# Sentinel rows of all routing regions written whole, by eight 2.3 MB DMAs inside the first attention

### What does this kernel compute?

```python
x = L0_attn_x
x = _layernorm(x + _L0_attn_ref(x, L0_attn_w_qkv, L0_attn_w_out), axis=-1)         # causal, 16 heads of 8
x = _layernorm(x + _L0_ffn_ref(x, L0_ffn_gate_w, L0_ffn_expert_w), axis=-1)        # top-1 of 8 linear experts
x = _layernorm(x + _L1_attn_ref(x, ...), axis=-1)                                  # window 65 and 25 global keys
x = _layernorm(x + _L1_ffn_ref(x, ...), axis=-1)                                   # top-2 of 8, hidden 512
...
def _moe_forward(x, router_w, router_b, w1, b1, w2, b2, top_k=2):
    logits = jnp.einsum('bsd,de->bse', x, router_w) + router_b
    top_vals, top_idx = jax.lax.top_k(logits, top_k)
    keep = jax.nn.one_hot(top_idx, E, dtype=logits.dtype).sum(-2) > 0
    gating = jax.nn.softmax(jnp.where(keep, logits, NEG_INF), axis=-1)
    h = jax.nn.relu(jnp.einsum('td,edh->eth', xf, w1) + b1[:, None, :])
    y = jnp.einsum('eth,ehd->etd', h, w2) + b2[:, None, :]
    out = jnp.einsum('etd,te->td', y, gf)
```

### Which lines change?

The eight DMAs behind the counts go. In their place ScalarE issues eight large DMAs in the first attention, in iterations 0, 1, 14 and 15 at (j, u) = (1, 1) and (3, 1). Each writes one whole region: 9 blocks of 512 rows, 128 x 9 pieces of 2,080 bytes, 2,340 KB, the source being the same block of `pads` nine times. GpSimd waits for all of them before its first send of each pair of batches; SyncE's wait for the spare blocks is part of that. `plan_blocks` loses the operation that copied the counts.

```diff
             for c in range(first, last):
                 if c == 0:
+                    pool.wait_ge(T.filled, 16 * (E + 1))
                     pool.wait_ge(L.x_out, 2 * (pair - 2))
...
     dve.wait_ge(L.route, L.steps * B // 2)
-    dve.tensor_copy(Z.table[:, 2 * BLOCKS:2 * BLOCKS + E], Z.count[:, :]).then_inc(M.plan, 1)
-    dve.tensor_tensor(Z.used[:, :], Z.count[:, :], Z.region[:, :], ALU.subtract).then_inc(M.plan, 1)
+    dve.tensor_tensor(Z.used[:, :], Z.count[:, :], Z.region[:, :], ALU.subtract).then_inc(M.plan, 2)
...
-def pad_region(eng, M, Z, e):
-
-    row = eng.value_load(Z.table[0:1, 2 * BLOCKS + e:2 * BLOCKS + e + 1], min_val=0, max_val=XR_ROWS - BLOCK)
-    eng.dma_start(Z.xr[bass.ds(row, BLOCK), :].rearrange("(p a) c -> p (a c)", p=P),
-                  Z.pads[e * BLOCK:(e + 1) * BLOCK, :].rearrange("(p a) c -> p (a c)", p=P)).then_inc(M.pads_in, 16)
+def fill_region(eng, M, W, e):
+
+    own = [P, REGION // BLOCK, BLOCK // P * XW]
+    eng.dma_start(W.x_rows[e * REGION:(e + 1) * REGION, :].rearrange("(k p a) c -> p k (a c)", p=P, a=BLOCK // P),
+                  W.pads[e * BLOCK:(e + 1) * BLOCK, :].rearrange("(o p a) c -> p o (a c)", o=1, p=P).to_broadcast(own)
+                  ).then_inc(M.spare_in, 16)
...
-    sp.wait_ge(M.plan, 1)
-    for e in range(0, E, 2):
-        pad_region(sp, M, Z, e)
     sp.wait_ge(M.plan, PLAN)
     weights(0)
-    sp.wait_ge(M.pads_in, 16 * E)
     for q in range(RINGS):
         sp.wait_ge(sent[q], 128 * len(range(q, B // 2, RINGS)))
     tokens(0)
...
-    act.wait_ge(M.plan, 1)
-    for e in range(1, E, 2):
-        pad_region(act, M, Z, e)
     upper_tokens(0)
...
-            sp.wait_ge(F0.spare_in, 16)
             out = a["out"].rearrange("b (a p) d -> p (b a) d", p=P)
             dispatched_sp(sp, F1, Z, L1.sent, out)
...
             def beside_first(i, j, u):
+                if i in (0, 1, B - 2, B - 1) and j in (1, 3) and u == 1:
+                    fill_region(act, F0, V0, 2 * (0, 1, B - 2, B - 1).index(i) + j // 2)
                 if (i, j, u) == (B, 3, 2):
                     mixture.keep_tokens(0, 0)
```

More of the change, by code:

```diff
@@ L1418, in __init__ @@
         self.passed = passed
-        self.plan, self.pads_in = s("plan"), s("pads_in")
+        self.plan = s("plan")
         self.base = 8 * GROUPS
@@ L1865, in build @@
         T.parts_out = F0.w_out
+        T.filled = F0.spare_in
         V0.x_rows, V0.pads = T.xr, a["pads"]
@@ L1890, in build @@
         Z.expert, Z.begun, Z.spot = (sb(n, [P, BLOCKS]) for n in ("which", "begun", "spot"))
-        Z.table = sb("table", [P, 2 * BLOCKS + E], I32)
+        Z.table = sb("table", [P, 2 * BLOCKS], I32)
         Z.xr, Z.wb_dram, Z.pads = T.xr, a["wb"], a["pads"]
```

### Where does the old version spend its time?

The page is one execution under the profiler, slowest core; times in us unless marked ns, Lnnn a source line. Parts: engine busy times, 40 slices in busy tenths (PEclk is TensorE's granted clock), DMA queues, the critical chain, the costliest instruction groups (busy, mean ns, idle before and its releaser), DMA issues.

```text
span 1066.8 us, 26584 instructions
## 1 busy us (share of the span) xinstructions
PE 937.7 (88%) x7176; PEld 714.2 (67%) x7176; DVE 763.4 (72%) x3527; ACT 582.3 (55%) x1234; POOL 678.0 (64%) x1412
## 2 busy tenths in 40 slices
PE   2999999999988998899999999999998439999940
PEld 1677777777755554777777777777886328777830
DVE  3888888888855775867777887877653328888836
ACT  2567666666741343456655565556533127777724
POOL 4566666666651333567678888888756525777755
PEclk9999999999998999799999999999856559999975
DMA  7121212121131342111111111112100096778627
GB/s 190 28 54 27 51 26 51 26 51 27 43 119 62 119 159 102 43 28 43 32 31 38 38 39 38 39 43 54 36 13 15 30 284 202 241 237 253 215 76 201
DMA packets 60748, 90.70 MB, mean 85 GB/s; under 512 B 13304, under 2 KB 33912, under 8 KB 60480
## 3 DMA queue, kind: packets, MB, share of 16 engines
q1 hardware_dynamic: 50416, 75.70, 24.6%
q0 software_dynamic: 4992, 10.30, 2.8%
q10 hardware_dynamic: 5232, 3.42, 1.2%
HBM read 49.22 MB, written 24.77 MB: 69 GB/s over the span
## 4 chain that ended last, share of the span: by engine, by line
PE 75%; DVE 9%; issue 5%; ACT 3%; POOL 3%; DMA 2%; SPq 2%; DVEq 0%; ACTq 0%; POOLq 0%
PE bank L384 6%; PE bank L1322 5%; PE bank L195 5%; PE bank L416 4%; PE bank L444 4%; PE bank L393 4%; PE bank L1543 4%; PE bank L1544 4%; PE bank L1545 4%; PE bank L287 4%; PE bank L191 4%; PE bank L259 4%; PE bank L451 3%; PE bank L388 3%; PE bank L425 3%
## 5 line engine op out<-in xcount | busy, mean ns | idle before, releaser
L580 ACT ACTIVATE p<-bank 128x512 f32<-128x512 f32 (+2 forms) x384 | 215.4, 566 | 187.9 <-PE bank L416 99.5
L742 DVE CUSTOM_DVE_ANT_0 bank<-bank,band 128x160 f32<-128x160 f32 x512 | 156.4, 346 | 85.1 <-PE bank L384 80.2
L742 DVE CUSTOM_DVE_ANT_0 bank<-bank,causal 128x128 f32<-128x128 f32 (+1 forms) x512 | 169.7, 387 | 55.1 <-PE bank L388 39.9
L978 POOL TENSOR_SCALAR_AFFINE_SELECT p<-p 128x380 f32<-128x380 f32 (+1 forms) x256 | 147.4, 605 | 63.3 <-ACT p L580 62.1
L1721 POOL DMA_INDIRECT y_rows<-p,later x92 | 107.9, 1173 | 64.5 <-DVE p L1674 42.5
L742 DVE DVE_READ_ACCUMULATOR2_ANT nm<- 128x1 f32 x1024 | 144.7, 141 | 0.1
L959 POOL TENSOR_SCALAR_AFFINE_SELECT p<-p 128x256 f32<-128x256 f32 (+1 forms) x192 | 91.1, 486 | 67.3 <-ACT p L580 63.7
L384 PE MATMUL bank<-ks,qs 128*128 128x186 f32 x512 | 121.4, 322 | 2.2 <-DVE nm L750 2.0
L416 PE MATMUL bank<-qs,ks 128*128 128x160 f32 x512 | 105.8, 312 | 0.5 <-ACT p L580 0.5
L384 PEld LDWEIGHTS bank<-ks,qs 128*128 128x128 f32 x512 | 84.4, 207 | 29.3 <-issue 19.1
L416 PEld LDWEIGHTS bank<-qs,ks 128*128 128x128 f32 x512 | 81.3, 208 | 8.0 <-issue 0.6
(11 more groups left out here) (223 smaller groups left out, 2344.2 us busy)
## 6 DMA issues: line engine op xcount, KB each, us to landing
qs<-parts SPq DMA_DIRECT2D x46, 512.0 KB
qs<-qf SPq DMA_DIRECT2D x88, 128.0 KB
later<-xr SPq DMA_DIRECT2D x23, 260.0 KB
qs<-later SPq DMA_DIRECT2D x40, 128.0 KB
parts<-xs SPq DMA_DIRECT2D x8, 512.0 KB
p<-in_w SPq DMA_DIRECT2D x12, 256.0 KB
xin<-in_x SPq DMA_DIRECT2D x16, 128.0 KB, 2.2
parts<-later SPq DMA_DIRECT2D x4, 512.0 KB
```

What stands on the lines that cost most here:

```text
L580: act.activation(pb[:, :, :].rearrange("p u c -> p (u c)")[:, lo:lo + cols], bank[:, 0:cols], ACT.Exp, scale=SCALE).then_inc(L.exp_done, 1)
L742: return dve.tensor_tensor_reduce(at, at, mask, -1.0, -BIG, ALU.add, ALU.min, nm[:, item:item + 1])
L978: pool.affine_select(out=at, in_=at, compare_op=ALU.is_ge, fill=0.0, base=base, pattern=[[0, 4], [sign, hi - lo]], channel_multiplier=-sig ...
```

### How fast was the old version?

| what | before |
|---|---|
| median of 3 runs | 1061.52 us (1059.81 to 1072.76) |
| profiled execution's own time; its span | 1068.54 us; 1066.8 us |
| PE, DVE, ACT, POOL busy over the span | 88%, 72%, 55%, 64% |
| PE busy in 60 to 300 us (first attention) | 238.87 of 240 us, DMA share 0.16 |
| PE busy in 860 to 871 us | 0.51 of 11 us, granted clock 0.50, DMA share 0.78 |
| PE busy in 871 to 1040 us (the 23 blocks) | 152.06 of 169 us, granted clock 0.94, DMA share 0.67 |

### Faster or slower?

The kernel now needs 1.4% more time.

The kernel became slower: 1077.7 us median (1070.95 to 1085.53, 4 runs) against 1061.14 us (1059.81 to 1072.76, 4 runs), a ratio of 1.0141 with a 95% interval of 1.0083 to 1.0199, which is 9 to 21 us.

The account below looks back on a forecast made before the run. It took TensorE to bound the first attention and the blocks, with DMA waits between them. From 1061.5 us it took 3.2 gain, added 5 for late queries and 2 for ScalarE: 1065.3 us, predicted as 1065, range 1055 to 1080.

Parts of the forecast that it names:

- The gain at the start of the blocks: Between attention and blocks: without the sentinels, last send 1.3 us sooner and block 0 1.9 us, 3.2 us passed to the end.
- The DMA engines full for 11 us by each fill: First attention: each fill moves 2,340 KB in 11 us, two per iteration of 17.6 us, so the DMA engines are full.
- The queries' load later by 1 to 2 us: First attention: queries' load 1 to 2 us later in three or four iterations, costing 5 us in all.
- no slack: First attention: the queries' load has no slack even now, since TensorE already waits 0.32 us for it.
- The term for transfers that come late: First attention: the queries' load, 1 to 2 us later in three or four iterations, counted as 5 us.
- ScalarE held by its second fill: First attention: second fill of a pair may hold ScalarE's exponentials some 0.5 us each, six times; 2 us counted.
- The sum: Whole kernel: 1061.5 - 3.2 + 5 + 2 = 1065.3 us; within 2% had chance 0.88.
- fills that hold ScalarE: First attention: if every fill holds ScalarE for most of its length, over 1085 us; slower by over 2% had chance 0.10.

### Why was the prediction right in direction and in range, and small in size?

The main cause of the measured outcome: the eight fills (the DMAs of 2.3 MB in the first attention), each of which keeps the 16 DMA engines full for 9 to 13 us, delay the small transfers that the first attention passes through DMA in every step, above all the 8 KB of row maxima that its softmax subtracts, which are copied from one SBUF tile to another in each step. Such a row transfer lands in 1.95 us in the kernel before and in up to 6.9 us beside a fill; TensorE waits 7.7 us for it where it waited for nothing, its clock then falls to half (for 13.6 us in the last iterations, where it had been full), and the first attention ends 14.9 us later. With the dependence on those rows alone taken away, and all fills in place, it ended 4.1 to 4.3 us late instead of 14.9, its last iterations had no half clock, and the kernel took 1067.2 us (0.65% above the kernel before) instead of 1077.7 (1.41% above). What the remaining 4 us are made of is shown only in part: later loads of the queries.

- *The gain at the start of the blocks, forecast 3.2 us.* Right in its mechanism: the landing of the last send of rows fell by 1.75 us (forecast 1.3, for which no row was given) and that of the first block by 1.6 (forecast 1.9), and TensorE started 3.4 us sooner behind the last send. It was said to pass on to the end whole. In the two profiled executions 2.0 us did, probably because full clock came 8.5 us behind TensorE's first matmul instead of 5.5; over the traces of three kernels without the fills and five with them it is 2.6 us, and with the fills halved, where full clock came at 5.6 us, 3.1.
- *The DMA engines full for 11 us by each fill.* Right: the fills land in 9.3 to 12.6 us, median 10.7, and the DMA share beside them is 0.96 (289 to 300 us).
- *The queries' load later by 1 to 2 us in three or four iterations, 5 us in all.* This is the step that failed. The load was indeed late (up to 5.1 us instead of 3.4), but TensorE did not wait longer for it: 3.4 us against 4.8, and not at all behind a fill. That it had "no slack" was read from a single wait of 0.32 us, behind a load that took 3.0 to 3.4 us in the ramp instead of the 2.4 of the steady iterations. The prediction passed over the rows of maxima, presumably because no wait for them stood in the trace before. Their slack was finite, though: in the last iterations row transfers of 5.7, 5.3 and 5.5 us made TensorE wait 0.95, 1.19 and 1.56 us, so one may take an estimated 3.9 to 4.7 us, 2 to 2.4 times its own 1.95. The term for transfers that come late was 5 us; the first attention lost 14.9, the clock's part included.
- *ScalarE held by its second fill, 2 us.* Nothing of it: every issue took 0.58 to 0.72 us, and eight DMAs of 8 KB issued at the same places cost nothing (1060.85 us against 1061.91 for the kernel before beside it). The issue that was held for 8.82 us at the start of the kernel stood behind a DMA of another kind, issued less than 1 us before it: a load of 2 MB that the kernel takes 512 bytes at a time. The fills, issued 9 to 11 us apart, did not hold the next, nor did half fills as little as 3.3 us apart. What held that one is not shown.
- *The clock.* It had no term. Of the 14.9 us, the waits for the rows are 7.7. Much of the rest is the half clock behind them: eight matmuls take 1.01 us there instead of 0.57, which over 13.6 us makes an estimated 5.9 us in the last iterations alone.
- *The sum*, 3.8 us slower, had the right sign for the right kind of reason (contention in the first attention beats the gain behind it) and a quarter of the size. That the time still fell into the range, 1055 to 1080 us, is in part luck: the one much slower outcome it named was fills that hold ScalarE, which they did not, and the rows of maxima and the clock, which made the loss, had no term.

That such traffic costs this much wherever it runs was ruled out: the same fills placed in the second layer left the kernel at 1063.7 us beside 1061.9 for the kernel before. They brought no gain there that the times show, either.

### What carries over to other kernels?

Before a large DMA is put into a stage "because the DMA engines are idle there", list every small transfer that the stage hands its data through and give each its slack, also those for which the trace shows no wait: slack is what the wait does not show. Here off-path transfers of 9 to 13 us made the 8 KB transfers issued 2 to 3 us behind them land 3 to 5 us later, and in a TensorE-bound stage the waits cost more than themselves, because the clock fell behind them. Such traffic is better put where nothing is passed through DMA at short notice, and then it must still gain something: in the second layer it did no harm that the times show and no good. Don't expect that cutting it into shorter or longer pieces of the same total will cure it. With each fill in two halves, the first attention still ended 11.6 us late, with the rows mostly in time and the queries late; with pieces four times as long, it ended 10 us later still.

### What did the runs show of the hardware that was not expected?

Issuing from another engine's queue gave a small transfer no quick turn here. The DMA records of the kernel before show a row transfer as eight pieces of 1 KB which start 1.4 us behind its issue (32.23 to 33.61 us), within 0.14 us of each other. Beside the first fill (issued on ScalarE's queue, the row on SyncE's) the first piece starts 4.5 us behind the issue (31.34 to 35.85), the last at 36.46, and the semaphore's last update stands at 38.24: some 3 us more, in which the fill's pieces of 2,080 bytes go first (in the eight such cases the first piece starts 3.9 to 4.5 us behind the issue), and 1.8 us between the last data piece and the last update instead of 0.5. With pieces of 8,320 bytes (379 ns on average) one row transfer's eight pieces came in pairs between the fill's, spread over 1.8 us (314.31 to 316.14). The Trainium skill (DMA: Bandwidth & Descriptors, "Queues, rings and completion order") says that a DMA engine serves its queues in turn, a whole packet at a time, typically some 9 to 17 descriptors and at most 64, and that the write of a semaphore comes only after all earlier writes of that engine, across its queues. The longer way from the last data piece to the last update, 1.8 us instead of 0.5, agrees with the second. As to the first, a fill is 1,152 / 16 = 72 pieces per engine, so by that page a turn would be an estimated eighth to a quarter of a fill, and at most nearly all of it; the 3 us are about a quarter of that fill's 11.7 us. No record here shows where a packet ends, so this stays an interpretation.
